# Adjoint chunks of an orthogonal filter moved from the end of a pivot group into the update slots of the next

**Profile.** The page is one execution under the profiler, slowest core; times in us unless marked ns, Lnnn a source line. Parts: engine busy times, 40 slices in busy tenths (PEclk is TensorE's granted clock), DMA queues, the critical chain, the costliest instruction groups (busy, mean ns, idle before and its releaser), DMA issues. The chain is left out here.

```text
span 4893.6 us, 105584 instructions
## 1 busy us (share of the span) xinstructions
PE 3739.6 (76%) x40048; PEld 2344.9 (48%) x40048; DVE 3059.7 (63%) x7758; ACT 1626.8 (33%) x2734; POOL 1117.2 (23%) x1743
## 2 busy tenths in 40 slices
PE   6883786787767697778787868777787872999994
PEld 5882585676656543443535343433535351333331
DVE  3258859757696416676675866676666754555555
ACT  2131423242232302324232324333242321555552
POOL 2000101000010012322223241423223243444442
PEclk9886676676766698889898989888898975999997
DMA  3210010010100130000000000000000001422223
GB/s 145 61 15 2 3 20 2 4 19 7 16 3 22 46 109 18 13 6 5 10 7 13 5 14 5 14 5 13 5 5 12 6 13 45 120 85 84 84 84 127
DMA packets 221298, 155.62 MB, mean 32 GB/s; under 512 B 166460, under 2 KB 187723, under 8 KB 219892
## 3 DMA queue, kind: packets, MB, share of 16 engines
q1 hardware_dynamic: 196664, 113.55, 8.8%
q0 software_dynamic: 20736, 27.45, 1.8%
q10 hardware_dynamic: 3456, 8.39, 0.5%
HBM read 102.15 MB, written 47.70 MB: 31 GB/s over the span
## 5 line engine op out<-in xcount | busy, mean ns | idle before, releaser
L2400 DVE TENSOR_TENSOR moe_hid<-moe_act,moe_ps 114x512 f32<-114x512 f32 x432 | 296.9, 688 | 336.5 <-ACT moe_act L2361 325.1
L1694 ACT ACTIVATE attn_probs<-attn_ps 128x1024 f32<-128x1024 f32 x320 | 300.4, 939 | 503.4 <-PE attn_ps L1378 501.3
L1378 PE MATMUL attn_ps<-attn_q2BD,attn_qk 64*128 64x512 f32 (+1 forms) x1280 | 346.6, 618 | 118.7 <-DVE halves L1951 76.1
L682 POOL MEMSET halves<- 32x48 f32 (+1 forms) x800 | 104.4, 131 | 1446.0 <-PE orth_ps L533 1412.9
L2301 PE MATMUL moe_ps<-moe_xT,moe_W 64*114 64x512 f32 x1728 | 414.7, 611 | 1.4 <-ACT moe_xT L2350 1.4
L1365 PE MATMUL attn_ps<-halves,attn_qk 64*128 64x512 f32 (+1 forms) x1280 | 355.2, 644 | 28.6 <-DVE halves L1939 18.6
L2418 POOL DMA_INDIRECT returned<-moe_y,moe_reply x288 | 275.7, 957 | 434.8 <-DVE moe_y L2389 342.9
L1285 POOL TENSOR_TENSOR attn_probs<-attn_probs,halves 128x512 f32<-128x512 f32 x128 | 148.6, 1168 | 897.6 <-ACT attn_probs L1694 897.1
L1271 POOL DMA_INDIRECT sent<-attn_parcel,attn_place_i x288 | 295.3, 1025 | 128.2 <-issue 82.7
L2361 ACT ACTIVATE moe_act<-moe_ps 114x512 f32<-114x512 f32 x432 | 258.0, 597 | 144.3 <-PE moe_ps L2301 135.5
L602 PE MATMUL orth_ps<-orth_tap,orth_Wt 32*128 32x58 f32 x5120 | 231.4, 348 | 75.1 <-DVE orth_E L797 32.4
(11 more groups left out here) (299 smaller groups left out, 7548.0 us busy)
## 6 DMA issues: line engine op xcount, KB each, us to landing
moe_W<-w SPq DMA_DIRECT2D x72, 342.0 KB
moe_W<-w SPq DMA_DIRECT2D x72, 171.0 KB
moe_x<-sent SPq DMA_DIRECT2D x72, 130.0 KB
sum_got<-returned SPq DMA_DIRECT2D x16, 512.0 KB, 4.8
dft_tab<-dft SPq DMA_DIRECT2D x1, 4640.0 KB, 21.2
spectrum<-dft_spec SPq DMA_DIRECT2D x5, 928.0 KB, 3.6
orth_E<-spectrum SPq DMA_DIRECT2D x20, 232.0 KB, 4.5
halves<-idft SPq DMA_DIRECT2D x8, 580.0 KB
```

The costliest lines, as they stand in the source:

```text
L1378: last = pe.matmul(pair_banks("score", n)[:, r, late * 2 * P:4 * P], tile_of(q, 1, j)[half], q2BD[half, (TILES2 * q + t) % 2, late:2, :, : ...
L1694: act.activation(probs[:, u % RP, :, late:2].rearrange("p b i h t -> p b (i h t)"), pair_banks("score", u)[:, :, late * 2 * P:4 * P], ACT.Exp,
L2400: dve.tensor_tensor(hid[:, j % 2, c, :], act1[:, c % 3, :], ps[0:EHC, 2 * (c % 3) + 1, :], ALU.mult).then_inc(S["hid_done"], 1)
```

**Timings so far.**

| | before |
|---|---|
| median time, us | 4913.43 |
| profiled execution, its own time, us | 4895.37 |
| its span, us | 4893.6 |
| mean granted TensorE clock (1 = full speed) | 0.824 |
| TensorE busy, us (share) | 3739.6 (76%) |
| VectorE busy, us (share) | 3059.7 (63%) |
| ScalarE busy, us (share) | 1626.8 (33%) |
| GpSimd busy, us (share) | 1117.2 (23%) |
| first and last H or V chunk matmul, us from the start | 220.3 and 1690.4 |

**Task.**

```python
vfft = rfft2(weight, s=(34, 34))                 # per frequency: V, 64 x 63 complex
wfft = vH @ vfft + eps * I                       # gram matrix, 64 x 64 with padding
ortho = I - 2.0 * (vfft @ solve(wfft, vH))       # one system for each frequency
zfft = ortho @ xfft                              # 16 images as right-hand sides
z = irfft2(zfft)
```

**Patch.** The H chunks of groups 0 to 2, and two of the four of group 3, are no longer chunk events of the slot after pivot 3. They are made in halves among the updates of the slots that follow, and their products Z too, in two parts; all their fills are read by ScalarE. Groups 0 and 2 get one chunk in each of four slots (after the updates n = 1, 3, 5, 7), group 1 two chunks in each of two slots, group 3 two in one slot (n = 0 to 3 and 5 to 8). GpSimd copies the solution to a buffer Y, which the products read, since the next group's gram matrices overwrite it. The tap tables and the weights (now one buffer for both kinds, reloaded) are loaded when the phase before has used them.

```diff
-def chunk_order(s):
...
-    if p == NP_ - 1:
-        out = [("H", g, c) for c in range(CL)]
-        if g + 2 < NGRP:
-            out += [("V", g + 2, c) for c in range(CL)]
-    return out
+PHASES = [("V", 0), ("V", 1), ("V", 2), ("H", 0), ("V", 3), ("H", 1), ("V", 4), ("H", 2), ("H", 3), ("H", 4)]
+AMONG = {8: [(0, 0)], 9: [(0, 1)], 10: [(0, 2)], 11: [(0, 3)], 13: [(1, 0), (1, 1)], 14: [(1, 2), (1, 3)],
+         16: [(2, 0)], 17: [(2, 1)], 18: [(2, 2)], 19: [(2, 3)], 21: [(3, 2), (3, 3)]}
...
+    if s == slot_of(last - 1, NP_ - 1) + 1:
+        yield "make", 0, ("H", last - 1, 0)
+        yield "make", 1, ("H", last - 1, 1)
+        yield "use", 0, ("H", last - 1, 0)
+        yield "use", 1, ("H", last - 1, 1)
+        return
...
+def among(s, n):
+
+    chunks = AMONG.get(s, [])
+    at = [(1, 3, 5, 7)] if len(chunks) == 1 else [(0, 1, 2, 3), (5, 6, 7, 8)]
+    for (g, c), places in zip(chunks, at):
+        if n in places:
+            k = places.index(n)
+            yield ("make", "use")[k // 2], g, c, k % 2
...
+                for what, g_, c_, k in among(s, n):
+                    if what == "make":
+                        for r in range(CL):
+                            yield s, ("H", g_, c_, 4 * k + r), "act"
+                    else:
+                        yield s, ("Z", g_, c_, k), "act"
...
-        Wt = s_.sb("Wt", [P, 2, C // CL, P])
+        Wt = s_.sb("Wt", [P, C // CL, P])
+        Y = s_.sb("Y", [P, FG, B])
...
+            def prefetch(k):
+                kind, g = PHASES[k]
+                h = "VH".index(kind)
+                if k >= 2:
+                    wait_filled(sp, PHASES[k - 2] + (CL - 1, 7))
+                sp.dma_start(tap[:, k % 2], tap_tab[h, g]).then_inc(tap_in[k % 2], 16)
+                if k == 0 or PHASES[k - 1][0] != kind:
+                    if k:
+                        wait_filled(sp, PHASES[k - 1] + (CL - 1, 7))
+                    sp.dma_start(Wt[:].rearrange("q k n -> q (k n)"), w_taps[h]).then_inc(w_in, 16)
...
                         updates(g, p, n)
+                        for what, g_, c_, k in among(s, n):
+                            if what == "make":
+                                make("H", g_, c_, 0, (k,))
+                            else:
+                                result(g_, c_, 0, (k,))
...
+                if p == NP_ - 1 and g < NGRP - 1:
+                    wait_read(pool, *stage_fills(g, p))
+                    pool.wait_ge(zeroed, CL * NCH * (X_ORDER[g, p] + 1))
+                    if g:
+                        wait_filled(pool, ("Z", g - 1, CL - 1, 1))
+                    pool.tensor_copy(Y[:], A[g % 2][:, :, P:NW]).then_inc(y_copied, 1)
```

More of the change, by code:

```diff
@@ L298, in chunk_events @@
         return
[L299 to L305, removed]
+    if s == slot_of(last - 1, NP_ - 1) + 1:
[4 more added lines that the diff above has]
+        return
+    g, p = UNIT.get(s - 1, (None, None))
+    of = {-1: 0, 0: 1}.get(s, g + 2 if p == NP_ - 1 else NGRP)
+    if of >= NGRP:
+        return
+    for c in range(CL):
+        yield "make", c % 2, ("V", of, c)
+        if c:
+            yield "use", (c - 1) % 2, ("V", of, c - 1)
+    yield "use", (CL - 1) % 2, ("V", of, CL - 1)
+def among(s, n):
[5 more added lines that the diff above has]
+            yield ("make", "use")[k // 2], g, c, k % 2
 def psum_fills():
@@ L389, in orthogonal_filter @@
         consts_in, x_in = s_.sem("consts_in"), [s_.sem("x_in0"), s_.sem("x_in1")]
-        tap_in = [s_.sem("tap_in_v"), s_.sem("tap_in_h")]
+        tap_in = [s_.sem("tap_in0"), s_.sem("tap_in1")]
         z_sent = [s_.sem("z_sent0"), s_.sem("z_sent1")]
+        w_in, y_copied = s_.sem("w_in"), s_.sem("y_copied")
         gram9_ps, gram9_out, trace_ps, ridged = (s_.sem(n) for n in ("gram9_ps", "gram9_out", "trace_ps", "ridged"))
@@ L399, in orthogonal_filter, with weight_loads @@
         GU = [(g, p) for _, (g, p) in sorted(UNIT.items())]
-        CHUNK_SEQ = [(kind, g, c) for s in range(-1, SLOT_LAST + 1) for kind, g, c in chunk_order(s)]
         CHUNK_BUF = {e: buf for s in range(-1, SLOT_LAST + 1) for what, buf, e in chunk_events(s) if what == "make"}
+        CHUNK_BUF.update({("H", g, c): 0 for chunks in AMONG.values() for g, c in chunks})
+        def weight_loads(k):
+            return 1 + sum(1 for j in range(1, k + 1) if PHASES[j][0] != PHASES[j - 1][0])
         def bank_of(key):
@@ L432, in mat, with send @@
             return A[g % 2][stripe(b), FI * c + f.start:FI * c + f.stop, cols]
-        def tap_uses(kind, g):
-            return sum(1 for k, h, c in CHUNK_SEQ if k == kind and c == 0 and h <= g)
         @block.sync
         def _(sp):
-            sp.dma_start(Wt[:, 0].rearrange("q k n -> q (k n)"), w_taps[0]).then_inc(consts_in, 16)
-            sp.dma_start(Wt[:, 1].rearrange("q k n -> q (k n)"), w_taps[1]).then_inc(consts_in, 16)
+            def prefetch(k):
[8 more added lines that the diff above has]
+                    sp.dma_start(Wt[:].rearrange("q k n -> q (k n)"), w_taps[h]).then_inc(w_in, 16)
+            def send(g, c, n):
+                wait_read(sp, ("Z", g, c, n))
+                for k in range(CL):
+                    first = 16 * n + 4 * k
+                    w = min(4, FI - first)
+                    src = zt[BR * k:BR * k + B, n, 0:P * w].rearrange("b (m c k) -> b m c k", c=2, k=C)
+                    dst = filtered[g][FI * c + first:FI * c + first + w].rearrange("f (c b k) -> b f c k", c=2, b=B)
+                    sp.dma_start(dst, src).then_inc(z_sent[n], 16)
+            prefetch(0)
             sp.dma_start(wf, w_flat).then_inc(consts_in, 16)
@@ L444, in _ @@
             sp.dma_start(power_f, power_f_tab).then_inc(consts_in, 16)
+            prefetch(1)
             for h in range(2):
                 sp.sem_inc(z_sent[h], 64)
-            zn = 0
             for s in range(-1, SLOT_LAST + 1):
-                for what, buf, (kind, g, c) in chunk_events(s):
[L450 to L465, removed]
-                        for n in range(2):
[L467 to L483, removed]
@@ new lines, in _ @@
+                for g, c in AMONG.get(s, []):
+                    if c == CL - 1:
+                        prefetch(PHASES.index(("H", g)) + 1)
+                    for n in range(2):
+                        send(g, c, n)
+                    if (g, c) == (NGRP - 2, CL - 1):
+                        for n in range(2):
+                            sp.wait_ge(z_sent[n], 64 * (CL * (NGRP - 1) + 1))
+                        sp.dma_start(late["tab"][:, 0], idft[0]).then_inc(early_in, 16)
+                        for k in range(NGRP - 1):
+                            sp.dma_start(late["zf"][:, k], filtered[k].rearrange("f (c n) -> f c n", c=2)
+                                         ).then_inc(early_in, 16)
+                        sp.dma_start(late["tab"][:, 1], idft[1]).then_inc(early_in, 16)
@@ new lines, in _ @@
+                for what, buf, (kind, g, c) in chunk_events(s):
+                    if kind == "V" and what == "make":
+                        if c >= 2:
+                            wait_filled(sp, ("M", g, c - 2, NCH - 1))
+                        elif g:
+                            wait_filled(sp, ("M", g - 1, c + 2, NCH - 1))
+                        if c == 1 and g >= 2:
+                            wait_filled(sp, ("G", g - 2, NP_ - 1, NCH - 1))
+                        sp.dma_start(e_of(buf)[:, :, P:NW],
+                                     spectrum[g].rearrange("q (f b) -> q f b", b=B)[:, FI * c:FI * c + FI, :]
+                                     ).then_inc(x_in[buf], 16)
+                        if c == CL - 1 and g:
+                            prefetch(PHASES.index(("V", g)) + 1)
+                    elif kind == "H" and what == "use":
+                        for n in range(2):
+                            send(g, c, n)
@@ L484, in _ @@
+            zn = CL * NGRP
             for n in range(2):
@@ L488, in _ @@
         def _(pe):
-            pe.wait_ge(consts_in, 16 * 6)
+            pe.wait_ge(consts_in, 16 * 4)
             pe.wait_ge(x_clear, 1)
@@ L588, in pivot_out, with make @@
                 last.then_inc(x_ps, 1)
-            def make(kind, g, c, buf):
-                h = 0 if kind == "V" else 1
+            def make(kind, g, c, buf, halves_=(0, 1)):
+                k = PHASES.index((kind, g))
                 if c == 0:
-                    pe.wait_ge(tap_in[h], 16 * tap_uses(kind, g))
-                for half in range(2):
+                    pe.wait_ge(tap_in[k % 2], 16 * (k // 2 + 1))
+                    pe.wait_ge(w_in, 16 * weight_loads(k))
+                for half in halves_:
                     for r in range(CL):
@@ L602, in make @@
                             last = pe.matmul(out[:, m],
-                                             Wt[stripe(r), h, 8 * half + m, :],
-                                             tap[stripe(r), h, :, FI * c:FI * c + FI], start=True, stop=True)
```

(29 more changed lines are left out.)

**Outcome.** New time over old: 0.9915, so faster.

The changed kernel takes 4866.98 us (median of 4 runs, 4858.16 to 4873.95) against 4912.63 us before in the same comparison: a ratio of 0.9915 with a 95% interval of 0.9891 to 0.9939, or 46 us. A second comparison on another occasion gave 4866.79 against 4906.68 us, ratio 0.9914 (0.9887 to 0.9940). The forecast was 4855 us in a range of 4820 to 4895.

What follows compares the result with a forecast made beforehand. TensorE was taken to bound the H stretches, VectorE the update slots. 146 us taken away less 81 us back left 65, shaded to 58: 4855 us, range 4820 to 4895.

Steps and rivals of the forecast that it cites:

- the term that comes back: Update slots taking the moved chunks: 81 us back, 18 each for groups 0 and 2, 28 group 1, 17 group 3.
- three stretches: H chunks after the last pivot of groups 0 to 2, TensorE mostly busy: 38, 46 and 41 us taken away.
- half of group 3: H stretch after group 3's last pivot: half of its 42 us taken away.
- the wait for the next V table: End of the H stretch: TensorE waits for the table, 5.83 us in group 0; now loaded early.
- the step that failed: Update slots, groups 0 and 2: VectorE runs dry 1 to 3 us per half, less per product; 4 to 5 a chunk.
- 16 us of idle TensorE: Update slot with one chunk: idle TensorE time to take the chunk's 7.4 to 9.5 us, but not for nothing.
- ScalarE as the only reader: Moved products in update slots: ScalarE alone reads them; the next update waits for TensorE and ScalarE.
- Groups 1 and 3: Slots taking two chunks: group 1 pays back 28 us; group 3, in the stretch 1573 to 1610, nearly all of 17.
- the 7 us by which the forecast was shaded: Whole sum: the 65 us left shaded to 58, as the waits in the ring are the least certain term.
- The slower outcome that was named: Interleaved halves break the ring's rhythm, 14 chunks over 11 us each; at 12, about 4935 us; slower by over 0.2%: 0.08.

**Why the prediction was right in the end and wrong in the term that comes back.**

**The main cause: three stretches left the path, and about two thirds of them came back.** The adjoint (H) chunks of groups 0 to 2 stood in three slots behind the last pivot of a group; a group has four pivots, p = 0 to 3, and a slot is about the time from one pivot's product on TensorE to the next. With the chunks out of them, and the next table loaded early, those three slots fell from 404.5 to 263.0 us, by 141.5 (140.0 in a second pair of traces). The update slots that took the chunks in grew by 93.0 us (86.9). Together with group 3 the filter became 47 to 53 us shorter, and the kernel 40 to 46 us faster, to 4867 us.

**What is taken away: the three stretches sized well, half of group 3 too high.** The prediction took 146 us off, 125 for groups 0 to 2 and 21 for half of group 3. From the first chunk product to the next pivot the three slots lost 124 us (130). They lost 18 us (10) more ahead of the chunks, in the updates of the last pivot, which had no term: the same products took 27.0 to 27.5 us at a granted clock of 0.75 to 0.81 where they had taken 33.1 to 33.3 at 0.65 to 0.71. Whether the change brings this is open, as one of the three took 33.1 us at 0.62 again in the second trace of the changed kernel. Group 3 gave 15 us (the slot behind its last pivot went from 75.4 to 60.3 us): from its first chunk product on, 45.4 us became 26.7, but the updates ahead took 33.6 us instead of 30.0. At the end of that slot TensorE waits for VectorE in both kernels, 3.9 us before and 4.9 after.

**The early table is a large part by itself.** The prediction saw the wait for the next V table, the taps of the group after next (5.8 us in group 0), and gave it no term of its own. With only that table asked for earlier in the kernel before, the three slots lost 22.6 to 28.2 us together, the filter ended 12 to 19 us earlier, and the kernel took 4882.0 instead of 4910.7 us. The rest of the change took another 112 to 119 us out of these slots, 8 to 15 us of it ahead of the chunks, and put 87 to 93 back. By the traces the table is thus 12 to 19 of the filter's 47 to 53 us, by the timed runs 28.7 of the kernel's 40 to 46. The two don't agree, and which share is right stays open: the two traced executions of the kernel before took 4895 and 4899 us, less than the medians of 4907 to 4913 of its timed runs. The request had stood behind the stores of three chunks' results, which wait for their evictions: in the trace of the kernel before it was issued at 654.04 us, behind 24 stores that took the queue from 637.24 to 654.00. The Trainium skill, "DMA: Bandwidth & Descriptors", in "Anatomy of one DMA — SWDGE (gpsimd) path", says that a semaphore wait of a DMA happens on the sequencer that issues it, before dispatch; on SyncE's queue here the trace agrees.

**What comes back: the step that failed.** The prediction held that half a chunk, put among the updates, would make the next update wait for TensorE and ScalarE and let VectorE run dry for 1 to 3 us, and less at each product: 4 to 5 us a chunk, and 18 us for each of groups 0 and 2. A chunk cost 6.8 to 8.4 us in the slots without p = 2 updates and 7.5 to 9.4 in the others, and groups 0 and 2 paid 31 to 32.5 us each. In the first such slot of the changed kernel VectorE waits three times for the updates, 2.60, 3.84 and 1.44 us, nearly all of the 8.1 us by which the slot grew; in the kernel before, the waits of these subtractions came to 0.2 us in the whole stage. The first two waits stand behind the two halves.

With an eighth of the products, and banks and order as they were, 2.02, 2.02 and 0.64 us stayed: 4.8 of the 8.1 us per chunk stay, and 3.3 go with the products. What stays at the halves comes from the order of the ring of PSUM banks. A half fills four of the seven banks. After it the next update needs the bank that VectorE reads last of the update before, so in that run it started when VectorE had nothing left, and VectorE waited the whole update through, 1.82 us and 0.20 to the reader. With all the products the half itself starts 2.89 us late, on a reading of VectorE, and half, row products and update then follow one another on TensorE, so there both limits lie close together. Cut to one bank, the wait at the first half fell to 1.44 us, by just one reading of 0.58. The slots, though, were not shorter than with four banks and an eighth of the products (58.25 us in both, for the first); the quarter of the products that was left still took 1.88 to 3.50 us. So the order is seen in the waits, but no run shows a kernel that gets the 4.8 us back. The prediction had the ring in view; it set the chunk against 16 us of idle TensorE, which the half could enter only behind VectorE's readings, and sized the wait too low.

Why a half takes four banks is a matter of the row tiles: its products run on four of them. The Trainium skill, "TensorEngine Tiling (Array Packing)", "Gotcha 1: PSUM Pressure", says that different row tiles write to different banks and can't access one at the same time. No run here put two on one bank.

**The clock makes the turn-taking dear.** In the trace of the changed kernel the granted clock in the slots of groups 0 and 2 is 0.64 to 0.75 of full speed on the mean, and the same 24 update products take 1.82 us at 0.50 (1.2 GHz) and 1.02 at 1.00 (2.4 GHz), as in these two windows of the first slot (length, busy us of TensorE, its weight loads, VectorE, ScalarE and GpSimd; then the granted clock):

```profile
691.69:693.51 1.82, 1.82 (x32) 1.54 (x32) 0.00 (x0) 1.59 (x3) 0.52 (x4) 0.50 0.00 0
696.88:697.90 1.02, 1.01 (x24) 0.80 (x24) 1.02 (x6) 0.00 (x0) 0.00 (x0) 1.00 0.00 0
```

It fell during the first half chunk (2.85 us at 0.67), behind 2.89 us of waiting, and stood at 1.00 again behind another wait of 1.77 us. The third wait of that slot was 1.44 us with an update of 1.82, and 0.64 us with one of 1.02 in the run with an eighth of the products. Both halves of the first slot have the slow update behind them, and the slower half chunk (3.68 us at 0.50, against 2.85 at 0.67) has the longer wait (3.84 against 2.60).

**ScalarE as the only reader: no large price, as forecast.** With each eviction cut to 2 of 29 frequencies the slots without p = 2 updates took 59.7, 61.4 and 61.7 us instead of 61.3, 61.8 and 61.6. So little of the wait there is ScalarE's, which the prediction named beside TensorE. Only where ScalarE also copies the last rows (p = 2) do these copies come late, 7.1 us of VectorE's waits against 2.5.

**Groups 1 and 3: sized well on the paying side.** 28 us were forecast for group 1, and 25 to 28.7 measured. For group 3, 17 us were forecast and 17.3 measured (37.0 to 54.3 us in the slot that took the two chunks; 16.4 in the second pair); against the 15 us that the slot before gave, it is a loss of 1 to 2 us. With the two chunks put back the pair of slots took 115.7 us against 114.6 to 115.2, and 120.3 in a run that changed groups 0 and 2 alone, so a few us can't be told here.

**The sum: partly luck.** By the two pairs of traces 157 and 155 us were taken away where 146 were forecast, and 110 and 103 came back where 81 were. The first miss, which holds the 10 to 18 us ahead of the chunks that were in no term, hid about two fifths of the second, and the 7 us by which the forecast was shaded hid another part. That the time came out 12 us from the forecast of 4855 is in part luck. The slower outcome that was named, over 11 us for each of the 14 chunks, didn't come: 110 us over 14 chunks is 7.9.

**Behind the filter.** The prediction had no term there. The unchanged code from the inverse transform to the experts took 16 and 28 us longer in the two traces of the changed kernel than in the matching ones before, while the timed difference, 40 to 46 us, is 7 us below the filter's gain. Over eight traces that stretch ranged from 2432 to 2467 us. Its cause wasn't found.

**What to carry to other kernels.**

Work that is moved into another stage's idle engine also takes places in what the two share; in a ring of PSUM banks with a fixed order, count for the next fill that matters which reading it must wait for with the moved fills in between, and price the wait as the whole of that fill once it is the last reading. Look for small loads that stand in a queue behind stores which wait: here, asking for one such table earlier took 28.7 us off the kernel, against 40 to 46 for the whole change, which includes it. Pieces that cost in their new place what they free in the old, as those of group 3 (15 us against 16 to 17), can be left where they are.

**What the runs showed that was not expected.**

A quarter of a half chunk's products, on one row tile, took 1.88 to 3.50 us, where all four row tiles together took 2.3 to 3.7: three quarters of the work were nearly free in time, but not in banks. And the same code behind the filter took from 2432 to 2467 us in eight traces, a spread of 35 us, nearly as large as the change itself; only the sum pivot by pivot shows what a change of this size did in its own stage.
